# Values and integers kept in SBUF between two attention input passes, and another order of work in the joined projection and routing

**Profile.** One profiled execution on the slowest core, in us unless ns is written; L12 is line 12 of the kernel. 1 busy time (PEld: TensorE's weight loads), 2 busy tenths in 40 slices (PEclk: granted clock), 3 DMA queues, 4 the chain that ended last, 5 costly groups with the idle time before them and its releaser, 6 DMA issues. The chain is left out here.

```text
span 4501.5 us, 71192 instructions
## 1 busy us (share of the span) xinstructions
PE 3654.4 (81%) x23492; PEld 2805.5 (62%) x23540; DVE 3363.6 (75%) x6250; ACT 2562.8 (57%) x5049; POOL 1774.6 (39%) x2209
## 2 busy tenths in 40 slices
PE   0069999998499999999996668888688864459999
PEld 0059999998499999999995421111122224459999
DVE  7948888887567777777767679999777765645555
ACT  4645555553344444444444679999788864424433
POOL 5757777776133333333330022222100012434444
PEclk9999999999699999999996655555555555569999
DMA  4335455454322222122224681000111111334442
GB/s 115 99 103 141 138 143 136 131 148 115 101 84 90 90 90 76 66 83 90 87 87 115 221 322 32 24 24 24 43 44 44 44 47 58 91 107 126 130 117 85
DMA packets 271288, 439.77 MB, mean 98 GB/s; under 512 B 46458, under 2 KB 207978, under 8 KB 260078
## 3 DMA queue, kind: packets, MB, share of 16 engines
q1 hardware_dynamic: 249518, 410.06, 29.6%
q0 software_dynamic: 20480, 25.87, 2.0%
q10 hardware_dynamic: 1024, 0.54, 0.0%
HBM read 328.24 MB, written 117.16 MB: 99 GB/s over the span
## 5 line engine op out<-in xcount | busy, mean ns | idle before, releaser
L1101 POOL TENSOR_TENSOR c_ap<-c_ac,c_ap 128x420 fp32r<-128x420 f32 x340 | 406.0, 1194 | 759.3 <-ACT c_ap L1260 759.3
L726 PE MATMUL b_pA<-ab_woutT,b_ys 128*105 128x192 f32 x3840 | 689.2, 326 | 1.2 <-ACT b_ho L646 0.4
L726 PEld LDWEIGHTS b_pA<-ab_woutT,b_ys 128*105 128x105 f32 x3840 | 610.3, 171 | 12.1 <-ACT b_ho L646 3.9
L564 POOL TENSOR_TENSOR b_ys<-b_hs,b_cb 128x525 f32<-128x525 f32 x384 | 506.9, 1320 | 221.7 <-DVE b_hs L791 179.7
L1985 DVE TENSOR_REDUCE g_raw<-g_pS 128x1 f32<-128x525 f32 x816 | 549.5, 703 | 31.7 <-PE g_pS L1940 30.4
L1961 ACT ACTIVATE g_pS<-g_pS,g_stt 128x525 f32<-128x525 f32 x816 | 553.7, 776 | 20.0 <-POOL g_stt L1914 19.1
L1940 PE MATMUL g_pS<-g_qk 16*128 16x262 bf16 (+1 forms) x1536 | 461.6, 408 | 94.3 <-ACT g_pS L1961 36.1
L791 DVE TENSOR_TENSOR_SCAN b_hs<-b_ae,b_pB 128x525 f32<-128x525 f32 x384 | 479.3, 1248 | 41.2 <-ACT b_ae L665 7.3
L1260 ACT ACTIVATE c_ap<-c_ac 128x420 fp32r<-128x420 f32 x340 | 189.3, 557 | 558.0 <-DVE c_ac L1427 556.3
L1169 PE MATMUL c_pD<-cw_wd,c_ap 128*105 128x192 f32 x4080 | 438.3, 257 | 27.1 <-POOL c_ap L1101 27.1
L1169 PEld LDWEIGHTS c_pD<-cw_wd,c_ap 128*105 128x105 f32 x4080 | 423.7, 171 | 51.3 <-POOL c_ap L1101 38.2
(11 more groups left out here) (387 smaller groups left out, 7977.4 us busy)
## 6 DMA issues: line engine op xcount, KB each, us to landing
b_cb<-dram_ct SPq DMA_DIRECT2D x64, 1050.0 KB, 5.9
c_wb<-dram_wt SPq DMA_DIRECT2D x60, 840.0 KB, 9.7
b_cb<-dram_ct SPq DMA_DIRECT2D x64, 525.0 KB
dram_slots<-g_empty SPq DMA_DIRECT2D x32, 772.0 KB, 21.2
c_wb<-dram_wt SPq DMA_DIRECT2D x20, 1050.0 KB, 6.4
o_xr<-dram_slots SPq DMA_DIRECT2D x64, 258.0 KB, 4.7
dram_qk<-f_qk SPq DMA_DIRECT2D x16, 787.5 KB
g_qk<-dram_qk SPq DMA_DIRECT2D x16, 787.5 KB, 4.2
```

The source lines that it names most:

```text
L564: pool.tensor_tensor(ys[:, u % RING, :], hs[:, u % RING, :], cb[:, g % 3, u % GU, :], ALU.mult).then_inc(s["ys"], 1)
L726: ins = pe.matmul(into, ys[:, u % RING, t * TP:(t + 1) * TP], woutT[:, u % NU, :], start=(u == 0 and t % 2 == 0), stop=(u % NU == NU - 1), ...
L1101: nc.gpsimd.tensor_tensor(ap[LO][:, r, :], ac[:, r, :], ap[HI][:, r, :].bitcast(F32), ALU.subtract)\
```

**Starting point.**

- time, median of 3 runs: 4510.53 us (4503.53 to 4511.26)
- the profiled execution: 4503.24 us, span 4501.5 us
- TensorE matmul busy: 3654.4 us, 81% of the span
- VectorE busy: 3363.6 us, 75%
- ScalarE busy: 2562.8 us, 57%
- GpSimd busy: 1774.6 us, 39%
- HBM: 328.24 MB read, 117.16 MB written

**Task.**

```python
def fake_quant(x, n_bits=8):
    qmax = 2 ** (n_bits - 1) - 1
    scale = jnp.maximum(jnp.max(jnp.abs(x)) / qmax, 1e-08)
    return jnp.clip(jnp.round(x / scale), -qmax - 1, qmax) * scale
# attention inputs
qkv = jnp.einsum('bnc,oc->bno', fake_quant(x), fake_quant(w_qkv)) + b_qkv
...
attn = jnp.einsum('bhnd,bhmd->bhnm', fake_quant(q), fake_quant(k)) * scale
...
# joined projection and routing
out = jnp.einsum('bnc,oc->bno', fake_quant(out), fake_quant(w_proj)) + b_proj
h = h + out
...
logits = jnp.einsum('bsd,de->bse', normed, w_router)
probs = jax.nn.softmax(logits, axis=-1)
expert_idx = jnp.argmax(probs, axis=-1)
keep = onehot * (jnp.cumsum(onehot, axis=1) <= CAP)
```

**Patch.** The transposed integers and the values of all 16 batches get SBUF tensors that live over both input passes; their stores, their loads and the DRAM scratch go. The second pass is written out instead of looped. In the routing, the output bias has a semaphore of its own, the order of the loads changes, GpSimd adds the first pair's bias after it has made the masks, TensorE projects before it waits for router weights and masks, the even batch's projection stands a turn's transposes and logits earlier, VectorE makes each batch's integers inside the statistics of the pair before, and `normed` comes behind destinations and shares.

```diff
+        xT = both.enter_context(nc.sbuf_tensor("ef_xT", [KC, NB, KT, S], BF16))
+        vb = both.enter_context(nc.sbuf_tensor("ef_vb", [TP, NB, TT, D], F32))
...
             def turn(b, i, k, last):
                 if b + 2 < NB:
                     load(b + 2, i + 1, k)
-                store_columns(b, k)
-                if b:
-                    store_values(b - 1, 1 - k)
...
             def columns(b, i, k):
                 act.wait_ge(s["tr"], at(b, 1, 1))
-                act.wait_ge(s_o1[k], i * 16)
-                act.wait_ge(s["vv"], at(b, 2, -2))
...
-                dve.wait_ge(s_o2[k], i * 16)
-                dve.wait_ge(s["vmax"], at(b, 1, -1))
                 if b + 2 < NB:
                     integers(b + 2, i + 1, k)
...
-            def load(b, i, k):
-                sp.wait_ge(s["qk"], at(b, 6, -6))
-                sp.sem_inc(s_gs, 1)
-                sp.dma_start(xT[:, k, :, :].rearrange("p c l -> p (c l)"), xt_d[b]).then_inc(s_x[k], 16)
-                sp.wait_ge(s["vb"], at(b, 1, -1))
-                sp.sem_inc(s_gs, 1)
-                sp.dma_start(vb[:, k, :, :].rearrange("p t d -> p (t d)"), v_d[b]).then_inc(s_x[k], 16)
...
-                pe.wait_ge(s_x[k], i * 32 + 32)
...
-            two_a_turn(pe, NB, body)
+            written_out(NB, body)
...
-            sp.dma_start(bp[:, :], wide(b_proj)).then_inc(s_w, 16)
+            sp.dma_start(bp[:, :], wide(b_proj)).then_inc(s_bp, 16)
             for m in range(R):
                 sp.dma_start(base[:, m, :, :], pairs(h2, m)).then_inc(s_h[m], 16)
-            sp.dma_start(lnw[:, :], wide(ln_w)).then_inc(s_w, 16)
-            sp.dma_start(wr[:, :, :], w_router.rearrange("(c p) e -> p c e", p=KC)).then_inc(s_w, 16)
+                if m == 0:
+                    sp.dma_start(lnw[:, :], wide(ln_w)).then_inc(s_w, 16)
+                    sp.dma_start(wr[:, :, :], w_router.rearrange("(c p) e -> p c e", p=KC)).then_inc(s_w, 16)
...
-            pool.wait_ge(s_w, 48)
-            biased(0)
...
                                pattern=[[1, TP]], channel_multiplier=-1).then_inc(s_i, 1)
+            pool.wait_ge(s_bp, 16)
+            biased(0)
             biased(1)
...
-            pe.wait_ge(s_w, 48)
-            pe.wait_ge(s_i, 2)
             project(0)
             project(1)
+            project(2)
+            pe.wait_ge(s_w, 32)
+            pe.wait_ge(s_i, 2)
             for q in range(2):
                 transposes(0, q)
             logits(0)
-            project(2)
             for m in range(NP):
                 if m + 1 < NP:
                     project(2 * m + 3)
+                if m + 2 < NP:
+                    project(2 * m + 4)
                 places(m)
                 if m + 1 < NP:
                     for q in range(2):
                         transposes(m + 1, q)
                     logits(m + 1)
-                if m + 2 < NP:
-                    project(2 * m + 4)
...
-            dve.wait_ge(s_w, 48)
...
                 result(m, 0)
+                if 2 * m + 2 < NB:
+                    integers(2 * m + 2)
                 st.after(result(m, 1))
+                if 2 * m + 3 < NB:
+                    integers(2 * m + 3)
...
                 choice(m, st)
+                destinations(m, st)
+                shares(m)
                 if m + 1 < NP:
                     normed(m + 1)
-                destinations(m, st)
-                shares(m)
                 outputs(m)
-                if m + 2 < NP:
-                    for q in range(2):
-                        integers(2 * m + 4 + q)
                 st.end()
```

More of the change, by code:

```diff
@@ L1476, in quant_scale, with attention_inputs @@
     st.after(nc.vector.reciprocal(inv, sc))
[L1479 removed]
+def attention_inputs(nc, xn_d, qk_d, vq_d, K):
     v = nc.vector
[L1484 to L1505, removed]
[L1506 to L1784 removed]
@@ new lines, in attention_inputs, with _, load, turn @@
+    with ExitStack() as both:
+        xT = both.enter_context(nc.sbuf_tensor("ef_xT", [KC, NB, KT, S], BF16))
+        vb = both.enter_context(nc.sbuf_tensor("ef_vb", [TP, NB, TT, D], F32))
+        with ExitStack() as ctx:
+            sb = lambda name, shape, dt=F32: ctx.enter_context(nc.sbuf_tensor("e_" + name, shape, dt))
+            sem = semaphores(nc, ctx, "e_")
+            ps = lambda name, shape, dt=F32: ctx.enter_context(nc.psum_tensor("e_" + name, shape, dt))
+            x, xr = sb("x", [TP, 2, TT * D]), sb("xr", [TP, 2, TT * D])
+            xb = sb("xb", [TP, 2, TT * D], BF16)
+            y = sb("y", [128, 3, S])
+            mq, mv = sb("mq", [128, 3, NB]), sb("mv", [TP, NB])
+            pT = ps("pT", [KC, 2, 1024], BF16)
+            pQ = ps("pQ", [128, 3, 1024])
+            s_all, s_m0, s_k, s_gs = (sem(n) for n in ("s_all", "s_m0", "s_k", "s_gs"))
+            s_x = [sem(f"s_x{k}") for k in range(2)]
+            s = {n: sem("q_" + n) for n in ("xr", "xb", "tr", "xT", "qk", "vv", "y", "max", "vb", "vmax")}
+            block = ctx.enter_context(nc.Block())
+            KV = ((0, 4), (4, TT))
+            @block.sync
+            def _(sp):
+                def load(b, i, k):
+                    sp.wait_ge(s["xr"], at(b, 1, -1))
+                    sp.sem_inc(s_gs, 1)
+                    sp.dma_start(x[:, k, :].rearrange("p (t d) -> p t d", t=TT),
+                                 xn_d[bass.ds(b * TT, TT), :, :].rearrange("t p d -> p t d")).then_inc(s_x[k], 16)
+                for k in range(2):
+                    load(k, 0, k)
+                def turn(b, i, k, last):
+                    if b + 2 < NB:
+                        load(b + 2, i + 1, k)
+                written_out(NB, turn)
+            @block.gpsimd
+            def _(pool):
+                pool.wait_ge(s_m0, 5)
+                pool.partition_all_reduce(K["gmax"][:, 3:6], K["amax"][:, 3:6], 128, bass.bass_isa.ReduceOp.max)\
+                    .then_inc(s_all, 1)
+            @block.tensor
+            def _(pe):
+                for n in ("tr", "qk", "vv"):
+                    pe.sem_inc(s[n], CREDIT)
+                def transposes(b, k):
+                    pe.wait_ge(s["xb"], at(b, 1, 1))
+                    pe.wait_ge(s["xT"], at(b, 1, 0))
+                    for c in range(KT):
+                        for t in range(TT):
+                            ins = pe.transpose(pT[:, c, t * (TP + 1):t * (TP + 1) + TP],
+                                               xb[:, k, t * D + c * KC:t * D + (c + 1) * KC], K["ident"][0:TP, 0:TP])
+                    ins.then_inc(s["tr"], 1)
+                transposes(0, 0)
+                def body(b, i, k, last):
+                    pe.wait_ge(s["xT"], at(b, 1, 1))
+                    for r in range(3):
+                        pe.wait_ge(s["y"], at(b, 3, r - 2))
+                        if r < 2:
+                            pe.wait_ge(s["vb"], at(b, 2, r - 1))
+                        for lo, hi in CUT:
+                            for c in range(KT):
+                                ins = pe.matmul(pQ[:, r, OFF + lo:OFF + hi], K["wcT"][:, c, r * 128:(r + 1) * 128],
+                                                xT[:, b, c, lo:hi], start=(c == 0), stop=(c == KT - 1))
+                        ins.then_inc(s["qk"], 1)
+                    if last < 2:
+                        transposes(b + 1, 1 - k)
+                    for r, (lo, hi) in enumerate(KV):
+                        pe.wait_ge(s["y"], at(b, 3, r + 1))
+                        for t in range(lo, hi):
+                            col = (t - lo) // 2 * 512 + t % 2 * D
+                            for c in range(KT):
+                                ins = pe.matmul(pQ[0:TP, r, col:col + D], xT[:, b, c, t * TP:(t + 1) * TP], K["wvT"][:, c, :],
+                                                start=(c == 0), stop=(c == KT - 1))
+                        ins.then_inc(s["vv"], 1)
+                written_out(NB, body)
+            @block.scalar
+            def _(act):
+                for n in ("xT", "y"):
+                    act.sem_inc(s[n], CREDIT)
+                def columns(b, i, k):
+                    act.wait_ge(s["tr"], at(b, 1, 1))
+                    for c in range(KT):
+                        ins = nc.scalar.activation(
+                            xT[:, b, c, :].rearrange("p (t l) -> p t l", t=TT),
+                            pT[:, c, 0:TT * (TP + 1)].rearrange("p (t l) -> p t l", t=TT)[:, :, 0:TP], ACT.Copy)
+                    ins.then_inc(s["xT"], 1)
+                columns(0, 0, 0)
+                def body(b, i, k, last):
+                    for r in range(3):
+                        act.wait_ge(s["qk"], at(b, 3, r + 1))
+                        act.wait_ge(s["max"], at(b, 3, r - 2))
+                        nc.scalar.activation(y[:, r, :], pQ[:, r, OFF:OFF + S], ACT.Identity,
+                                             bias=K["bc"][:, r:r + 1], scale=K["cq"][:, 0:1]).then_inc(s["y"], 1)
+                    if last < 2:
```

(150 more changed lines are left out.)

119 lines of the change are left out of this document (removed).

**Effect.** New time over old: 0.9894, so faster.

The changed kernel takes 4460.12 us (median of 4 runs, 4458.08 to 4462.98) against 4510.9 us for the kernel before, run beside it (4 runs, 4503.53 to 4511.34): 50.8 us less, ratio 0.9894 with a 95% interval of 0.9878 to 0.9909. The profiled execution takes 4459.76 us, its span 4458.1 us. The profiled execution of the kernel before is the quickest of its runs, about 7 us under their median, so stretches taken from the two traces add up to less than the medians do.

A forecast was written before the change was run, and what follows sets the result against it. It took transfers to hold the second input pass, VectorE's work the first, and projections behind logits and a mask wait the routing. 18 + 16 + 11 = 45 us off 4510.5 gave 4465.5, predicted as 4466 us, range 4450 to 4484.

The forecast's parts named there:

- waits for transfers: Second attention input pass: TensorE's 31.3 us of idle time end almost wholly on the reload of the values from DRAM.
- 18 us forecast: Second attention input pass with its start: gain from dropping both reloads there and both stores in the first pass.
- ScalarE's 70.5 us of busy time as the floor: Second input pass: ScalarE's eviction of 96 tiles, about 71 us, is what remains without the reloads.
- a possible 10 us for TensorE at the lower clock: Second input pass: if TensorE stays at the lower clock, a matmul floor some 10 us above the eviction floor.
- the forecast's reason that VectorE's own work holds it: First input pass: VectorE's own work holds it, so leaving out its stores gives about nothing.
- 2.3 us for each of seven turns, 16 us: Routing turns: the early even-batch projection, less rounding and later norm scaling, saves 2.3 us a turn, 16 us in seven.
- 4.3 less 1 for rounding: Routing turn: the 4.3 us between the two result rows leave the cycle; about 1 us of rounding comes into it.
- where 1 was charged: Routing turn: scaling the rows by the norm after destinations and shares adds another 1 us.
- 11 us forecast: Routing's start: gain from the bias on its own semaphore and projections ahead of TensorE's 26.4 us wait for a mask.
- the first result follows the first residual load: Routing's start: with the bias's own semaphore and projections moved ahead, the first result follows that load, worth 11 us.

**Why the prediction was right, and which of its terms were mis-sized.**

- **The main cause of the gain is that the second attention input pass was held by transfers, and the change takes the reload of integers and values out of it.** From its first eviction to its last store the pass went from 90.9 to 68.2 us, and its start from 10.0 to 5.3. With the change to the input passes alone the kernel took 4476.4 us against 4510.7. When the same bytes were loaded again into buffers that nobody reads, the pass took 85.0 us: 16.8 of the 22.7 us were back with no engine waiting for a load, and VectorE waited 28.4 us for its own stores to land (14.9 before, 7.2 after the change). Writing the pass's loop out without the rest left it at 90.2 us. The forecast said "waits for transfers", and that holds.
- **The gain of that pass was mis-sized: 18 us forecast, 27.4 measured** (22.7 + 4.7). Of the 27.4 us, 22.8 are idle time of ScalarE, which evicts the projections (32.0 to 9.2 us), and 4.6 its busy time. The forecast took ScalarE's 70.5 us of busy time as the floor, let more of the idle time stand than did, and kept a possible 10 us for TensorE at the lower clock. None of this stood. Evictions that follow each other without a gap take 65.9 us for the 96. The granted clock rose from 0.74 to 0.97 (1.0 in the middle of the pass, the 2.4 GHz level) as TensorE went from 68.1 busy us of 91.0 to 60.0 of 68.2. It fell to 0.78 when the unread loads brought pauses back. The Trainium skill says in "TensorE: Matmul & The Clock Gate", section "What's actually happening", that "the default state is throttled, and activity releases the throttle"; by that rule a pass that stops waiting for data gets a faster TensorE in addition, and these three clocks agree. How much of the gain the clock carries by itself, no run separates.
- **The first pass gained nothing, as forecast:** 112.7 us before, 112.6 after, though its two stores a batch are gone. VectorE is its fullest engine (about 17.5 of 20 us before), which fits the forecast's reason that VectorE's own work holds it; no run tried that.
- **The routing's turns gained 13.9 us, where 2.3 us for each of seven turns, 16 us, was forecast.** The step that failed is the count of turns: the seventh has no projection's result left in it and lost 0.66 us. The six others gained 14.6 us, 2.4 each. The terms of a turn were near: with the projection put back behind the logits and the rounding of integers back at the turn's end, all seven turns take 232.4 us instead of 213.8, so moving the two gives 18.6 us, 3.1 in each of the six turns, where 4.3 less 1 for rounding was counted. Scaling the rows by the norm behind destinations and shares costs 232.4 - 227.7 = 4.7 us, 0.67 a turn, where 1 was charged. What the forecast left out is a collision: in five turns the second batch's rounding now begins while GpSimd adds a bias, and takes 1.09 to 2.01 us instead of 0.98. In each of these turns the gain and what the rounding took beyond 0.98 us add up to 2.7 us.
- **The routing's start was mis-sized: 11 us forecast, 7.8 measured.** The step that failed is "the first result follows the first residual load". TensorE does project right away (3.1 us after the first memset), and the first residual rows land 6.4 us after that memset. But GpSimd, which has to add the bias, stands idle for 11.1 us after its memsets with no semaphore to wait for, and the first result starts 17.7 us after the first memset. When the bias was put ahead of everything else there, it started after an idle time of 11.2 us, and the stretch stayed at 62.7 us. In the trace two MODIFY_POOL_CONFIG entries of GpSimd stand at the start of that idle time (3661.6 us). The Trainium skill puts about 6 us on the first call to freshly loaded code after that instruction, without a visible instruction, in "GPSIMD Engine Reference", section "2.1 Instruction dispatch"; the trace shows the same sort of gap, 11 us long, and here the 11 us count. The idle time behind such entries goes with the DMA load: in the same trace it is 6.0 us where the DMA engines are nearly idle (share 0.07) and 9.0 to 10.2 us in three places with 0.89 to 1.09; at the routing's start they are 0.97 and more busy from 3665 us on. That the loads lengthen it was not tried by taking them away. Before the change the same entries stand at the stage's start too, and a wait for the router's weights (13.7 us) was long enough to cover them.
- **The total, 4466 us forecast and 4460.1 measured, is nearer than its parts, and that is luck:** the pass's 9 us too little and the routing's 5 us too much partly cancel.

**What to carry to other kernels.**

In this case the DMA share was near 1 in a stage and every compute engine had gaps, and keeping data in SBUF paid by more than the waits for loads: VectorE's wait for its own stores fell from 14.9 to 7.2 us, and TensorE with fewer pauses had a granted clock of 0.97 instead of 0.74. The floor left behind is then read from an engine's rate without gaps, not from its busy time in the starved pass. Moving one product ahead of a long block on TensorE pays only what the other products behind that block leave open, here about 3 of the 11.1 us (9.71 + 1.36) that VectorE idled for projections in a turn. A gain per turn is multiplied by the turns that have the work in them, six of seven here. And a wait that is removed at a stage's start may have covered another one, so look for what else the waiting engine does there.

**What was not expected of the hardware.**

GpSimd's bias addition and VectorE's rounding do not run side by side. Rounding one batch's integers, 1575 elements a partition, takes VectorE 0.98 us alone. One turn of the changed kernel:

```profile
3779.03 4.24 POOL L2392 TENSOR_TENSOR n_base<-n_base,n_bp 105x1920 f32<-105x1920 f32 x1 [2.27 <-DMA n_base<-dram_h]
...
3782.29 1.82 DVE L2551 TENSOR_SCALAR n_oq<-hn_o 128x1575 bf16<-128x1575 f32 x1
```

The addition ends at 3783.27 and the rounding at 3784.11, 0.84 us later. The same 0.84 us stand between the two ends wherever a rounding begins during an addition, in all traces of this document: when the rounding takes 2.13 us at the routing's start, 3.87 us with the additions moved, and 5.00 us at the start of the kernel before. So beside the addition the rounding gets almost nothing done. The addition takes 4.2 to 4.3 us, and 5.0 only where it begins while a rounding runs. VectorE's results keep their length beside it (1.47 us for three instructions). The Trainium skill says in "GPSIMD Engine Reference", section "8. Key points", that GpSimd shares its SBUF interfaces with VectorE, with contention for VectorE's instructions in a two-port mode or with two inputs in SBUF; the durations agree, and which mode VectorE's instruction runs in no row here shows. The other surprise is the 11 us idle time of GpSimd told above.
